# Other places in the SP queue for the row store, the row loads and the clearing writes of a GRU stage

## The chip, the cores and the metric

One NeuronCore of a Trainium2 chip runs the whole program. The metric is the device time of one execution in microseconds (us). The kernel before takes 3860.84 us, the median of three runs (3859.69 to 3861.16). Engines are TensorE (PE, and PEld for its weight loads), VectorE (DVE), ScalarE (ACT), GpSimd (POOL) and SyncE (SP). SP computes nothing here; it waits on semaphores and issues DMA transfers, in program order.

## The reference, cut to what matters

The program is one block of a network: a GRU over time, a differential attention, a second attention and a mixture of experts. Only the GRU matters for this change:

```python
def cell(h, x):
    gi = x @ W_ih + b_ih
    gh = h @ W_hh + b_hh
    i_r, i_z, i_n = jnp.split(gi, 3, axis=-1)
    h_r, h_z, h_n = jnp.split(gh, 3, axis=-1)
    r = jax.nn.sigmoid(i_r + h_r)
    z = jax.nn.sigmoid(i_z + h_z)
    n = jnp.tanh(i_n + r * h_n)
    h_new = (1.0 - z) * n + z * h
    return (h_new, h_new)
```

It runs for 512 steps over a batch of 4 with a width of 512. The rows of `yk_dram` are used much later, by the experts: each expert scatters its outputs there, so the 24 MB must first be zero.

## The kernel before, in words

`gate_inputs_stage` computes, ahead of the recurrence, the input part of the gates (`gi`) for the first 32 steps, and of gate z for all steps. `gru_stage` then runs the 512 steps as 16 blocks of 32 steps (`NBL` = 16). While block `kb` runs, the input parts of gates r and n for block `kb + 1` are computed on the side, in `NG` = 8 groups, `c` = 0 to 7: groups 0 to 3 give gate r, groups 4 to 7 gate n. Four steps belong to each group. Ahead of each of these steps TensorE runs one of the group's four matmuls with 128 columns (line 373, tile `gru_pgi`), and then the step's own small matmuls (line 348). At a group's first matmul it waits for the group's weights (`weights_in`, line 370). All the work is in order on each engine, so a late weight holds up the step behind it as well.

SP feeds this. For each group it waits until the matmuls of the group ahead are done (`gi_psum`, line 271), and then issues `fill_weights`: 256 KB, SBUF to SBUF, into the tile `right` (groups 0 to 3) or `left` (groups 4 to 7). The tiles have one copy each, so the fill of a group can't be issued earlier. Behind the fill SP issues what else is due in that group:

- `store_r` (line 277): gate r's input part for the next block, 256 KB from `r_stage` to `rows_dram` in HBM. It waits for VectorE's `keep_r` (`gi_out`).
- `load_rows` (line 285): the rows of the next block come back from HBM, four transfers (`j` = 0 to 3) of 128 KB, each into four partitions, into that half of the double buffer `rows` which the running block does not read. ScalarE copies one row of it into PSUM at each step (line 400), and waits on `rows_in` before it starts on the next block's half.
- the clearing writes (line 299): 1 MB of zeros each, from one tile to `yk_dram`. 24 pieces cover it.

Nothing else but the queue's own order and these semaphores sets when a transfer starts. In the stage ahead, line 113 stores the gate inputs to `rows_dram` (256 KB each) and line 119 loads the four transfers of rows for the first block, back to back.

Of the kernel before, what the change touches and what calls it, by code (L numbers as in the profile page):

```python
# [15 lines left out]
P = 128  # L16
B, T, D = 4, 512, 512
KD = D // P
# [194 lines left out]
def gru_stage(nc, t, b_hh, next_weights):  # L213
# [8 lines left out]
    with ExitStack() as ctx:  # L222
        sem = ctx.enter_context(Sems(nc, "gru_"))

        def sb(name, shape):
            return ctx.enter_context(nc.sbuf_tensor("gru_" + name, shape, F32))
# [5 lines left out]
        NG, NBL = 2 * KD, T // 32  # L232
# [5 lines left out]
        zeros, r_stage = sb("zeros", [P, 1, D]), sb("r_stage", [P, D])  # L238
# [7 lines left out]
        zero_set, cleared = sem("zero_set"), sem("cleared")  # L246
# [16 lines left out]
        @block.sync  # L263
        def _(sp):
            sp.sem_inc(rows_in, 16 * KD)
            yk = t.yk_dram.rearrange("(n r p) d -> n p r d", r=4, p=P)
            pieces = CHOICES // (4 * P)

            def fill_weights(kb, c):
                if kb * NG + c > 0:  # L270
                    sp.wait_ge(gi_psum, kb * NG + c)
                to = right if c < KD else left
                sp.dma_start(to[:], wih[:, :, c * P:(c + 1) * P]).then_inc(weights_in, 16)

            def store_r(kb):
                sp.wait_ge(gi_out, kb * NG + KD + 1)
                sp.dma_start(t.rows_dram[kb + 1].rearrange("b t j f -> (b t) j f")[:, :, 0:P],
                             r_stage[:].rearrange("p (j f) -> p j f", j=KD)).then_inc(r_stored, 16)

            def load_rows(kb, js):  # L280
                sp.wait_ge(r_stored, 16 * (kb + 2))
                if kb > 0:
                    sp.wait_ge(rz_seeded, 32 * kb)
                for j in js:
                    sp.dma_start(t.rows[32 * j:32 * j + B, (kb + 1) % 2 * 32:(kb + 1) % 2 * 32 + 32, :],
                                 t.rows_dram[kb + 1][:, :, j, :]).then_inc(rows_in, 16)

            sp.wait_ge(zero_set, 1)
            for kb in range(NBL - 1):
                for c in range(NG):  # L290
                    fill_weights(kb, c)
                    if c == KD:
                        store_r(kb)
                    elif c == KD + 1:
                        load_rows(kb, (0, 1))
                    elif c == KD + 2:
                        load_rows(kb, (2, 3))
                    elif kb * KD + c < pieces:
                        sp.dma_start(yk[kb * KD + c], zeros[:].broadcast_to([P, 4, D])).then_inc(cleared, 16)
            sp.wait_ge(rows_in, 16 * KD * NBL)  # L300
            sp.sem_inc(rows_in, 16 * KD)

            sp.wait_ge(gi_psum, (NBL - 1) * NG)
            w = t.ahead2[:].rearrange("p (n c f) -> p n c f", n=3, c=KD)
            for n, W in enumerate(next_weights):
                for jj in range(KD):
                    sp.dma_start(w[32 * jj:32 * jj + 32, n, :, :],
                                 W.rearrange("(jj c i) n -> jj i c n", jj=KD, c=KD)[jj]).then_inc(ahead_in, 16)
            sp.wait_ge(ahead_in, 16 * 3 * KD)
            sp.wait_ge(cleared, 16 * pieces)  # L310
# [2228 lines left out]
```

## Time and profile before

| | us |
|---|---|
| median of three runs | 3860.84 |
| the profiled execution, its own time | 3860.84 |
| its span in the trace | 3859.1 |
| the recurrence, from step 0 to step 511 | about 147 to 1856 |

The profile gives the busy time of each engine, waits by the engine that released them, and the DMA transfers. "Landing" is the time from the issue of a transfer until its semaphore has its full count. "Granted clock" (PEclk) is the share of the full 2.4 GHz that TensorE got; the other level is 0.50, or 1.2 GHz. In a strip of 40 slices each digit or number is the mean of one slice.

### The profile page before, as it was taken

The numbers are of one execution on the slowest core, as the hardware profiler recorded it, in microseconds if no ns is written. First come the engines' busy times: TensorE is split into PE (matmuls) and PEld (weight loads), VectorE is DVE, ScalarE is ACT, GpSimd is POOL, SyncE is SP. The second block draws the span as 40 slices with busy tenths as digits, with TensorE's granted clock in tenths as the row PEclk, the third lists the DMA queues.
The fourth block names the chain that finished last, engine by engine and source line by source line (L and its number), as shares of the span: only waits on it lengthen the run. The fifth ranks groups of instructions, "written<-read, shape, count | busy, mean of one in ns | idle before, by whom it ended". The sixth has DMA issues, their size and how long they took to land. (4 is left out here: it accounts for less than half of the span.)

```text
span 3859.1 us, 151424 instructions
## 1 busy us (share of the span) xinstructions
PE 3552.8 (92%) x60904; PEld 2229.6 (58%) x60935; DVE 2140.5 (55%) x6360; ACT 1598.7 (41%) x4769; POOL 469.6 (12%) x973
## 2 busy tenths in 40 slices
PE   5899999999999999998799999968899998899999
PEld 2577777777777777776444444324433333455554
DVE  2355555555555555555477777744466666532228
ACT  0255555555555555554345445432344443321110
POOL 1000000000000000000122222200000000024430
PEclk8999999999999999999899999989999998999999
DMA  4222222211111111111111111010111111159987
GB/s 141 87 72 82 71 71 71 73 26 25 25 29 25 27 27 30 28 27 33 57 51 46 38 49 46 19 68 34 50 57 57 57 57 40 51 182 311 309 252 296
DMA packets 220453, 298.87 MB, mean 77 GB/s; under 512 B 19955, under 2 KB 159503, under 8 KB 216416
## 3 DMA queue, kind: packets, MB, share of 16 engines
q1 hardware_dynamic: 201536, 244.94, 20.5%
q10 hardware_dynamic: 8032, 25.70, 2.2%
q0 software_dynamic: 10816, 27.33, 2.2%
q8 instruction: 41, 0.67, 0.1%
q14 instruction: 28, 0.23, 0.0%
HBM read 156.83 MB, written 63.96 MB: 57 GB/s over the span
## 5 line engine op out<-in xcount | busy, mean ns | idle before, releaser
L348 PE MATMUL gru_prz<-ahead,h 128*4 128x160 f32 (+1 forms) x32768 | 1179.6, 273 | 36.7 <-DVE h L460 15.3
L348 PEld LDWEIGHTS gru_prz<-ahead,h 128*4 128x4 f32 x32768 | 718.0, 87 | 215.7 <-DVE h L460 113.0
L348 PE MATMUL gru_pn<-ahead,h 128*32 128x128 f32 x16384 | 636.1, 273 | 3.4 <-issue 3.4
L348 PEld LDWEIGHTS gru_pn<-ahead,h 128*32 128x32 f32 x16384 | 490.5, 110 | 38.4 <-issue 3.7
L437 DVE STREAM_TRANSPOSE gru_tr<-gru_prz 128x160 f32<-128x160 f32 x512 | 178.9, 349 | 386.4 <-PE gru_prz L348 386.4
L410 ACT ACTIVATE gru_d<-gru_narg 128x8 f32<-128x8 f32 (+1 forms) x1024 | 222.5, 217 | 274.9 <-DVE gru_narg L448 270.0
L325 POOL COPY gru_rd<-giT 128x16 f32 x512 | 110.7, 216 | 1565.3 <-DVE h L460 1565.3
L441 DVE STREAM_TRANSPOSE gru_tn<-gru_pn 128x32 f32<-128x32 f32 (+1 forms) x1024 | 194.9, 228 | 160.7 <-PE gru_pn L348 160.7
L977 DVE TENSOR_REDUCE da_mx<-da_ps 128x2 f32<-128x1024 f32 (+3 forms) x256 | 201.1, 816 | 131.8 <-PE da_ps L670 131.8
L460 DVE TENSOR_TENSOR_SCAN h<-gru_d,gru_rd 128x16 f32<-128x16 f32 (+1 forms) x1024 | 207.5, 203 | 112.5 <-ACT gru_rd L412 112.5
L406 ACT ACTIVATE gru_rd<-gru_tr 128x20 f32<-128x20 f32 x512 | 122.3, 239 | 343.3 <-DVE gru_tr L437 343.3
L373 PE MATMUL gru_pgi<-gru_right,gru_left 128*128 128x128 f32 x960 | 234.0, 326 | 31.2 <-issue 29.1
L884 ACT ACTIVATE da_probT<-da_ps 128x1024 f32<-128x1024 f32 (+3 forms) x256 | 169.4, 701 | 193.7 <-PE da_ps L691 193.7
L373 PEld LDWEIGHTS gru_pgi<-gru_right,gru_left 128*128 128x128 f32 x960 | 143.0, 188 | 119.6 <-issue 119.6
L400 ACT ACTIVATE gru_prz<-rows 128x256 f32 x512 | 198.5, 388 | 22.7
L601 POOL TENSOR_SCALAR_AFFINE_SELECT da_probT<-da_probT 128x256 f32<-128x256 f32 x256 | 141.8, 564 | 418.2 <-ACT da_probT L884 418.1
L398 ACT ACTIVATE gru_d<-h 128x16 f32<-128x16 f32 x512 | 120.7, 236 | 165.3 <-DVE h L460 165.3
L448 DVE TENSOR_TENSOR_SCAN gru_narg<-gru_tn,gru_rd 128x16 f32<-128x16 f32 (+1 forms) x1024 | 188.3, 203 | 0.0
L2149 PE MATMUL ex_pg<-ahead,ex_xT 128*128 128x384 f32 x512 | 175.9, 487 | 0.3 <-DVE ex_xT L2255 0.3
L1661 DVE TENSOR_REDUCE fa_mx<-fa_ps 128x2 f32<-128x1024 f32 x128 | 150.5, 1217 | 44.8 <-PE fa_ps L1480 44.7
L451 DVE STREAM_TRANSPOSE gru_tz<-gru_prz 128x96 f32<-128x96 f32 x512 | 144.7, 283 | 0.6 <-PE gru_prz L348 0.6
L1700 DVE TENSOR_TENSOR fa_total<-fa_total,fa_probT 128x2048 f32<-128x2048 f32 x48 | 109.9, 2290 | 55.1 <-ACT fa_probT L1601 55.1
(307 smaller groups left out, 4736.1 us busy)
## 6 DMA issues: line engine op xcount, KB each, us to landing
ahead<-in_L_ffn_gate_up_proj SPq DMA_DIRECT2D x64, 768.0 KB, 8.7
yk<-gru_zeros SPq DMA_DIRECT2D x29, 1024.0 KB, 5.0
ex_wd<-in_L_ffn_down_proj ACTq DMA_DIRECT2D x64, 384.0 KB, 7.7
ahead<-yk SPq DMA_DIRECT2D x16, 1536.0 KB, 9.6
gru_right<-ahead SPq DMA_DIRECT2D x60, 256.0 KB, 2.7
gru_left<-ahead SPq DMA_DIRECT2D x60, 256.0 KB, 2.7
ahead<-wide SPq DMA_DIRECT2D x15, 1024.0 KB, 4.7
ahead<-xnT SPq DMA_DIRECT2D x15, 1024.0 KB, 4.5
```

What stands on the lines that cost most here:

```text
L348: last = nc.tensor.matmul(rows(j), of(c), whh[:, c, j, cols], start=False, stop=True, skip_group_check=True)
L373: last = nc.tensor.matmul(pgi[:, 0:P], left[:, k, :], right[:, k, :], start=(k == 0), stop=(k == KD - 1))
L400: nc.scalar.activation(prz[:, 1 - par, R0:Z2], t.rows[:, bass.ds((s + 1) & 63, 1), :].rearrange("p o f -> p (o f)"), ACT.Copy).then_inc(rz ...
L410: nc.scalar.activation(d0[:, of, 2:4], narg[:, of, 3:4].broadcast_to([P, of.stop - of.start, 2]), ACT.Tanh).then_inc(tanh_done[n], 1)
L437: nc.vector.transpose(tr[:].rearrange("p c x -> p (c x)"), prz[:, par, R0:Z1]).then_inc(tr_done, 1)
L441: nc.vector.transpose(tn[:, cols], pn[:, par, cols]).then_inc(tn_done[n], 1)
L448: nc.vector.tensor_tensor_scan(narg[:, of, :].rearrange("p c o -> p (c o)"), tn[:, part.start * 32:part.stop * 32:2], rn[:, of, :].rearran ...
L460: nc.vector.tensor_tensor_scan(t.h[:].rearrange("p c x -> p (c x)")[:, part.start * 32:part.stop * 32:2], d0[:, of, :].rearrange("p c o -> ...
L884: nc.scalar.activation(probT[:, n % 2, 2 * part:2 * part + 2, n * P:T], ps[:, KBANK[2 * part]:KBANK[2 * part] + 2, n * P:T], ACT.Exp, scal ...
L977: nc.vector.tensor_reduce(mx[:, i, a, 2 * part:2 * part + 2], ps[:, bank:bank + 2, 0:(i + 1) * P], AX, ALU.max).then_inc(max_done, 1)
L1661: nc.vector.tensor_reduce(mx[:, i, 2 * half:2 * half + 2], ps[:, 2 * half:2 * half + 2, :], AX, ALU.max).then_inc(max_done, 1)
L2149: last = nc.tensor.matmul(pg[:, u % 2, 0:2 * I], xT[:, u % 2, k, :], wg[:, u, k, :], start=(k == 0), stop=(k == KD - 1))
```

## The change

`store_r` moves from group 4 to group 5. All four row loads are issued in group 6, where before two were issued in group 5 and two in group 6. The clearing writes are numbered anew: before, each of blocks 0 to 5 issued one in groups 0, 1, 2, 3, and blocks 0 to 4 one in group 7 (29 writes, five of which repeat a piece that another group writes too); now each group of blocks 1, 2 and 3 issues one, 24 in all, behind whatever else that group issues.

```diff
-            def load_rows(kb, js):
+            def load_rows(kb):
                 sp.wait_ge(r_stored, 16 * (kb + 2))
                 if kb > 0:
                     sp.wait_ge(rz_seeded, 32 * kb)
-                for j in js:
+                for j in range(KD):
                     sp.dma_start(t.rows[32 * j:32 * j + B, (kb + 1) % 2 * 32:(kb + 1) % 2 * 32 + 32, :],
                                  t.rows_dram[kb + 1][:, :, j, :]).then_inc(rows_in, 16)
...
             for kb in range(NBL - 1):
                 for c in range(NG):
                     fill_weights(kb, c)
-                    if c == KD:
+                    if c == KD + 1:
                         store_r(kb)
-                    elif c == KD + 1:
-                        load_rows(kb, (0, 1))
-                    elif c == KD + 2:
-                        load_rows(kb, (2, 3))
-                    elif kb * KD + c < pieces:
-                        sp.dma_start(yk[kb * KD + c], zeros[:].broadcast_to([P, 4, D])).then_inc(cleared, 16)
+                    if c == KD + 2:
+                        load_rows(kb)
+                    n = (kb - 1) * NG + c
+                    if 0 <= n < pieces:
+                        sp.dma_start(yk[n], zeros[:].broadcast_to([P, 4, D])).then_inc(cleared, 16)
```

The instructions of SP's queue in groups 4 to 7 of block 1, before (`gru_left` is the tile of the weights of groups 4 to 7, `gi_rows` is `rows_dram`, `yk` is what the clearing writes fill):

```order
L273 DMA gru_left<-ahead 128x4x128
L277 DMA gi_rows<-gru_r_stage 512x1x128
L273 DMA gru_left<-ahead 128x4x128
L285 DMA rows<-gi_rows 4x32x256 x2
L273 DMA gru_left<-ahead 128x4x128
L285 DMA rows<-gi_rows 4x32x256 x2
L273 DMA gru_left<-ahead 128x4x128
L299 DMA yk<-gru_zeros 128x4x512
```

And now, groups 4 to 7 of block 1 (block 1 is one of the three that carry the clearing writes):

```order
L273 DMA gru_left<-ahead 128x4x128
L298 DMA yk<-gru_zeros 128x4x512
L273 DMA gru_left<-ahead 128x4x128
L277 DMA gi_rows<-gru_r_stage 512x1x128
L298 DMA yk<-gru_zeros 128x4x512
L273 DMA gru_left<-ahead 128x4x128
L285 DMA rows<-gi_rows 4x32x256 x4
L298 DMA yk<-gru_zeros 128x4x512
L273 DMA gru_left<-ahead 128x4x128
L298 DMA yk<-gru_zeros 128x4x512
```

The four row loads now stand in a row between the fills of groups 6 and 7, and in block 1 a clearing write stands behind them. In block 0 SP's queue now reads as follows, and blocks 4 to 14 read the same, with no clearing write:

```order
L273 DMA gru_right<-ahead 128x4x128 x4
L273 DMA gru_left<-ahead 128x4x128 x2
L277 DMA gi_rows<-gru_r_stage 512x1x128
L273 DMA gru_left<-ahead 128x4x128
L285 DMA rows<-gi_rows 4x32x256 x4
L273 DMA gru_left<-ahead 128x4x128
```

No instruction moves on the other engines.

## Rows read from the trace of the kernel before

**Rows 1.** Page, part 2: granted clock in 40 slices of the span.
```profile
PEclk8999999999999999999899999989999998999999
```

**Rows 2.** Waits of TensorE, 135 to 1840 us: total us, times, longest us.
```profile
PE gru_pgi L373 <- DMA gru_left<-ahead: 1.2, 3, 0.4
```

**Rows 3.** Timeline of SP's queue, groups 5 to 7 of block 0: start, duration, instruction.
```profile
207.42 0.62 SPq L273 DMA_DIRECT2D gru_left<-ahead  x1
208.08 1.44 SPq L285 DMA_DIRECT2D rows<-gi_rows  x2
220.88 0.68 SPq L273 DMA_DIRECT2D gru_left<-ahead  x1
221.60 1.26 SPq L285 DMA_DIRECT2D rows<-gi_rows  x2
234.15 0.68 SPq L273 DMA_DIRECT2D gru_left<-ahead  x1
234.87 0.62 SPq L299 DMA_DIRECT2D yk<-gru_zeros  x1
```

**Rows 4.** Timeline of TensorE, first matmuls of groups 5 and 7; idle before, releaser.
```profile
210.64 0.48 PE L373 MATMUL gru_pgi<-gru_right,gru_left 128*128 128x128 f32 x2 [0.39 <-DMA gru_left<-ahead]
...
237.23 0.48 PE L373 MATMUL gru_pgi<-gru_right,gru_left 128*128 128x128 f32 x2 [0.24 <-issue]
```

**Rows 5.** Line 273 alone, the fill issued at 207.42 us.
```profile
  PE gru_pgi L373: 0.4, 1
...
DMA to landing us min/median/max: 2.9/2.9/2.9
```

**Rows 6.** DMA view, 207 to 221 us, 40 slices of 0.35 us: GB/s.
```profile
GB/s 0 0 0 23 23 293 282 183 67 41 41 50 32 23 26 23 29 26 26 20 26 26 29 23 26 32 23 26 26 23 15 9 6 6 9 3 0 0 0 0
```

**Rows 7.** Engines by stretch: busy us, granted clock, share of 16 DMA engines, GB/s.
```profile
210.00:217.50 7.50, 7.06 (x211) 5.60 (x201) 4.22 (x23) 3.87 (x16) 0.43 (x2) 1.00 0.27 29
```

**Rows 8.** Timeline of SP's queue in the stage ahead, 76 to 102 us.
```profile
78.08 2.72 SPq L119 DMA_DIRECT2D rows<-gi_rows  x4
80.85 20.96 SPq L113 DMA_DIRECT2D gi_rows<-gi_xin  x5
```

**Rows 9.** Line 113, stores issued from 80.5 to 81.5 us: durations, landing.
```profile
L113 SPq DMA_DIRECT2D gi_rows<-gi_xin x2: 562/2081/3600, 80.8 to 81.5; - x2
...
DMA to landing us min/median/max: 19.0/19.0/19.0
```

**Rows 10.** DMA issues of the whole span: count, KB each, median us to landing.
```profile
yk<-gru_zeros SPq DMA_DIRECT2D x29, 1024.0 KB, 5.0
...
gru_left<-ahead SPq DMA_DIRECT2D x60, 256.0 KB, 2.7
...
gi_rows<-gi_xin SPq DMA_DIRECT2D x17, 256.0 KB, 2.6
```

**Rows 11.** Timeline of VectorE in the stage ahead; idle before, releaser.
```profile
99.89 1.37 DVE L209 TENSOR_TENSOR gi_xin<-gi_pg,gi_rowb 128x512 f32<-128x512 f32 x2 [15.25 <-DMA gi_rows<-gi_xin]
```

**Rows 12.** Timeline of TensorE at the entry of the last block.
```profile
1753.05 0.86 PE L348 MATMUL gru_pn<-ahead,h 128*32 128x128 f32 x11 [3.40 <-issue]
```

**Rows 13.** Timeline of VectorE there: the last instruction of four steps.
```profile
1745.02 0.18 DVE L465 COPY wide<-h 128x16 f32 x1
1748.30 0.19 DVE L465 COPY wide<-h 128x16 f32 x1
1756.43 0.19 DVE L465 COPY wide<-h 128x16 f32 x1
1761.02 0.18 DVE L465 COPY wide<-h 128x16 f32 x1
```

**Rows 14.** Stretches around both idle times: columns as in rows 7.
```profile
1741.00:1749.00 8.00, 6.99 (x234) 5.64 (x236) 4.46 (x23) 4.46 (x19) 0.65 (x3) 1.00 0.87 198
...
1753.00:1758.00 5.00, 4.48 (x82) 3.27 (x86) 1.47 (x8) 1.48 (x6) 0.21 (x1) 0.50 0.67 138
1759.00:1767.00 8.00, 6.59 (x236) 5.35 (x228) 4.67 (x25) 4.18 (x18) 0.43 (x2) 1.00 0.00 0
```

**Rows 15.** The same columns, after the idle time in the stage ahead.
```profile
100.00:106.00 6.00, 5.36 (x28) 1.38 (x32) 1.26 (x2) 0.00 (x0) 0.00 (x0) 0.50 0.35 94
```

**Rows 16.** The same columns, a block with five clearing writes and one without.
```profile
246.40:353.10 106.70, 103.21 (x3152) 84.19 (x3143) 60.15 (x297) 55.08 (x224) 8.13 (x34) 1.00 0.25 76
...
779.80:886.50 106.70, 103.25 (x3150) 84.23 (x3142) 60.11 (x296) 55.15 (x225) 8.15 (x34) 1.00 0.12 27
```

## The prediction

> **What bounds the kernel now.** I read the strips of the page first. TensorE has nine tenths of its clock or more through the whole recurrence, slices 2 to 19 of 40 [rows 1], and 1.00 in the two blocks that I looked at more closely [rows 16]. The recurrence is a chain: a step takes 3.28 us from one last instruction to the next (1748.30 - 1745.02, [rows 13]), and PE is busy for 103 of the 106.7 us of a block [rows 16]. What counts is therefore not how much SP moves, but whether a transfer is late for TensorE, because TensorE runs the group matmul and the step's matmuls in one order and everything waits for the step.
>
> Next I listed what TensorE waits for in the recurrence. For the fills of `left` it waits three times in 60, 1.2 us in total, at most 0.4 us [rows 2]. So the fills are hidden now, but by how much? Block 0 shows it. The fill of group 7 is issued at 234.15 [rows 3], and the matmul that needs it starts at 237.23, 3.08 us later, held up by nothing but issue [rows 4]. A fill lands after 2.7 us [rows 10]. One that landed after 2.9 us already made TensorE wait: issued at 207.42, landed at 210.3, matmul at 210.64, so TensorE starts 0.3 us after the landing [rows 3 to 5]. There is practically no slack. A fill that comes later by some amount costs the recurrence that amount, in full.
>
> **What the row loads occupy.** The third view is the DMA one. After the fill has gone at up to 293 GB/s, the two row loads behind it crawl at 20 to 30 GB/s, and the last bytes move in the slice that ends at 219.6 (36 slices of 0.35 us from 207) [rows 6]. While they crawl, 0.27 of the 16 DMA engines is busy, that is about four engines [rows 7]. Two row loads issued at 208.08 thus occupy four engines until 11.5 us later. The next fill is issued 12.8 us after them (220.88): the present order just fits.
>
> (The Trainium skill, page "DMA: Bandwidth & Descriptors", section "Why a DMA increments its semaphore by 16 and not by 1", says that such a transfer is split over the largest number of engines up to 16 that divides the slowest dimension of both sides. The row loads have 4 there, the fills 128; the trace's 0.27 agrees.)
>
> Do four loads take twice as long, and does a transfer behind them wait? The stage ahead holds exactly this case. Line 119 issues the same four row loads at 78.08, and right behind them line 113 issues a store of 256 KB at 80.85 [rows 8]. Such a store lands after 2.6 us as a rule, this one after 19.0 us [rows 9, 10]: at 99.85, that is 21.8 us after the first row load was issued. VectorE, which needed its buffer, stood still for 15.25 us until 99.89 [rows 11].
>
> (The same page, in "Two DMAs through the same engine are not ordered", says that descriptors start in order but are pipelined, so that a later one may finish before an earlier. Taken by itself this would let a fill overtake the row loads, and the sum below would be near zero. The 19.0 us say that it does not get past them. By its word "start in order" the trace agrees.)
>
> **The change part by part.**
>
> *Row loads, all four in group 6 (15 blocks).* In block 0 they are issued from 221.60 on. The fill of group 7 is issued at 234.15 as before, because it depends only on group 6's matmuls, whose fill stands ahead of the row loads. It now stands behind four loads instead of two. By the stage ahead it lands 21.8 us after 221.60, at 243.4, and TensorE starts 0.3 us later, at 243.7 instead of 237.23. The stall is 6.4 us. Nothing hides it: step 28 of the block is queued behind the group matmul on TensorE, and VectorE, ScalarE and GpSimd all wait for that step. Lower bound: four loads are 512 KB (0.524 MB), which at the crawl of 26 GB/s [rows 6] take 20.2 us, 1.6 us less than 21.8, so a stall of 4.8. Upper bound: the fill goes behind all of them undiminished, another 0.5, so 6.9. I take 6.4, since its row is the very same sequence. 15 x 6.4 = 96 us.
>
> *TensorE's clock after each stall.* This is a second cost, with its own row. At the entry of the last block TensorE stands idle for 3.40 us [rows 12], and the granted clock then is 0.50 until about 1758.5, before it is 1.00 again [rows 14]. The two steps there take 8.13 and 4.59 us (1756.43 - 1748.30, 1761.02 - 1756.43, [rows 13]); less two normal steps, 6.56, that is 6.16 us too long, and less the idle 3.40 us it leaves 2.76 us for some 5.5 us at the low level. The 15.25 us wait in the stage ahead was likewise followed by 6 us at 0.50 [rows 15]. The new stall of 6.4 us is longer than the 3.40 us that were enough, so I expect the low level after each one. 15 x 2.75 = 41 us. Bounds: half as long at the low level gives 1.4, and 6.5 us at the same rate 3.3.
>
> *Clearing writes.* In blocks 0 to 5 they cost nothing now: the block from 246.4 with five of them and the one from 779.8 with none show PE busy for the same 103.2 us in 106.7 [rows 16]. They are hidden since they go out behind a fill, and have landed after 5.0 us, long before the next. Five fewer of them and none in block 0 therefore gain nothing, and in groups 0 to 5 and 7 of blocks 1 to 3 they stay hidden (in group 5 `store_r`, 256 KB, stands ahead, and both are through in about 8 us of 13.3). Only the one of group 6 loses its cover: on the four slow engines it stands behind the row loads and ahead of group 7's fill. Its price: 1024 KB land in 5.0 us, 256 KB in 2.7 [rows 10], so 768 KB cost 2.3 us and 1024 KB 3.1 us. Three blocks, 9 us (bounds 0, if it fits into the gaps of the row loads, and 3 x 3.6 = 11, see the next part).
>
> *The SP queue itself.* With the four row loads out, an issue of SP took 3.6 us instead of 0.56 in the stage ahead [rows 9]. In the changed kernel the clearing write of group 6 would be held like this, from 2.7 us after the first row load to 6.3 us after it, still well ahead of the fill of group 7, which comes 12.5 us after it. Cost nothing; the three occurrences are in the upper bound above.
>
> *`store_r`, one group later; no row loads in group 5.* `store_r` now finds its semaphore set, and nobody waits for it but `load_rows` a group (13.3 us) later; it lands within 3 us. The row loads must be in before the next block: they end about 22 us after 221.60, at 243.5, and the next block begins near 247 before the stall, so with it 9 us later. Zero. Fills of group 5 were late twice or so by up to 0.4 us [rows 2]; removing row loads behind them gains at most 1.2 us.
>
> **Sum.** 96 + 41 + 9 = 146 us onto the profiled execution, whose own time of 3860.84 us is also the median of the runs: 4007 us, 3.8% slower.
>
> **The rivals.**
>
> A, the stall without the clock. The four slow engines hold the fill, but the granted clock stays at 1.00 or recovers at once. For it: the clock stays at 1.00 in a whole block although PE is idle for a little in every step [rows 16]. Against it: 3.40 us were enough [rows 12, 14]. 96 + 9 = 105, 3966 us.
>
> B, not slower: the fill of group 7 isn't held up. The mechanism would be that row loads and fill share the four engines by turns and not one behind the other, or that the loads for `j` = 2, 3 use other engines than those for `j` = 0, 1. It decides at one point: row loads gone, or passed, 15.2 us after the first issue, since the fill has to be in by 236.9 (2.75 us after 234.15). For it: two loads are gone after 11.5 us, and no row of the recurrence shows four. Against it: the 19.0 us, in which the same four loads were not passed. Price zero, less up to 1.2 us of waits for fills that go: 3860 us.
>
> C, dearer: the held issues of SP ([rows 9]) reach the fills, or a stall brings the low clock back for longer, so that each block loses 6.9 + 3.3 us and more: 15 x 10.2 + 11 = 164, from 4025 us upwards.
>
> **How the numbers follow.** The forecast gets 0.78, A 0.10, B 0.04, C 0.08. The predicted time is the forecast's, 4007 us. Its own low end is 15 x (4.8 + 1.4) = 93, or 3954; its high end is C's 4025. From 3955 to 4028 the range takes in A and the near end of C. Within 0.2%, 8 us, is about what a measurement of this kernel can tell from no change. Slower by more than that is everything but B and a little doubt: 0.95. B's 3860 counts as the same: 0.04. Faster by more than 8 us has no mechanism here, as nothing that is removed is on the path: 0.01.
>
> **What would show it.** The line 373 should wait for `gru_left` about 15 times for some 6.4 us each, about 100 us in all, where it is 1.2 now, with the fill of group 7 landing near 9 us after issue in blocks 0 and 4 to 14, and near 12 in blocks 1 to 3, while all others stay at 2.7. The granted clock of a block should fall from 1.00 to about 0.97, and the steps behind each stall should take over 4 us. The landings of the clearing writes in group 6 should be far above 5.0. If group 7's fills land in 2.7 us, the argument from the stage ahead is wrong; if they are late but all steps behind them take 3.3 us, the clock term is.

## The result, and the profile after

| | median, us | ratio to before |
|---|---|---|
| before | 3860.49 | |
| changed | 4010.15 (4008.31 to 4016.02) | 1.0391 [1.0372, 1.0408] |

Both medians are of four runs. The change makes the kernel 3.9% slower, by about 150 us. The profiled execution has a span of 4008.1 us. Its recurrence runs from 147.4 to 2005.6 us, before from 148.2 to 1856.2, so the loss of about 150 us lies in it whole.

TensorE's waits from 135 to 2000 us in the changed kernel (total us, times, longest), to be set beside [rows 2]:

```profile
PE gru_pgi L372 <- DMA gru_left<-ahead: 123.7, 17, 10.4
```

SP's queue in groups 6 and 7 of block 0, to be set beside [rows 3]. The fill of group 6 is followed by all four row loads, and the fill of the next block's group 0 follows that of group 7 only 22.7 us later:

```profile
220.16 0.62 SPq L273 DMA_DIRECT2D gru_left<-ahead  x1
220.81 2.67 SPq L285 DMA_DIRECT2D rows<-gi_rows  x4
233.43 0.68 SPq L273 DMA_DIRECT2D gru_left<-ahead  x1
256.14 0.67 SPq L273 DMA_DIRECT2D gru_right<-ahead  x1
```

The landing of the fill issued at 233.43, and the matmul that needs it (beside [rows 4, 5]):

```profile
DMA to landing us min/median/max: 9.7/9.7/9.7
```
```profile
243.48 0.79 PE L372 MATMUL gru_pgi<-gru_right,gru_left 128*128 128x128 f32 x2 [7.21 <-DMA gru_left<-ahead]
```

The fill lands at 243.1 and TensorE starts 0.3 us behind it, 10.05 us after the issue; it was 3.08 before. The stall of this block is 7.0 us. The DMA view of 220 to 248 us, in slices of 0.7 us, shows why (GB/s):

```profile
GB/s 0 0 269 141 61 34 26 25 25 26 26 28 23 26 26 26 41 57 23 26 26 193 79 71 25 21 22 31 25 25 27 34 7 0 0 0 0 0 0 0
```

From slice 6 on everything crawls at about 26 GB/s, as in [rows 6] but twice as long. At slice 21 (234.7 us) the fill comes, at 193 GB/s: some 70% of its bytes pass within 2 us, about the share of the twelve engines that carry no row load. The crawl then goes on to slice 32 (243 us), and only there is the rest of the fill done.

The clock, by stretches of the changed kernel (columns as in [rows 7]). The first three belong to block 0, the next two begin when TensorE resumes behind the stalls of blocks 5 and 1. The last two are stretches as long as one block: one from the end of block 4's stall into that of block 5, one around block 1's stall. Taken over the whole of blocks 4 and 1, the granted clock is 0.96 and 0.94.

```profile
235.00:243.40 8.40, 1.27 (x56) 1.02 (x46) 1.81 (x9) 1.72 (x7) 0.21 (x1) 0.70 0.43 40
243.40:248.50 5.10, 5.02 (x82) 3.66 (x86) 0.56 (x3) 0.24 (x1) 0.00 (x0) 0.50 0.00 0
248.50:256.00 7.50, 7.37 (x226) 5.90 (x214) 4.31 (x24) 3.85 (x16) 0.43 (x2) 0.99 0.00 0
...
834.80:839.10 4.30, 4.30 (x63) 3.03 (x66) 0.35 (x1) 0.24 (x1) 0.00 (x0) 0.50 0.00 0
362.20:368.00 5.80, 5.80 (x98) 4.17 (x98) 1.02 (x5) 0.68 (x3) 0.00 (x0) 0.50 0.05 20
...
717.00:833.00 116.00, 105.53 (x3136) 85.42 (x3136) 60.17 (x296) 55.08 (x224) 8.14 (x34) 0.97 0.13 25
339.00:458.00 119.00, 105.89 (x3140) 85.66 (x3136) 60.06 (x297) 55.00 (x224) 8.15 (x34) 0.94 0.32 95
```

Behind each of the 15 stalls TensorE works at 0.50, for 3.5 (block 11) to 5.8 us (block 1), and then at full clock again. The last instructions of steps 27 to 29 in block 0 give the price; below them stand those of steps 27 and 28 in the kernel before:

```profile
237.30 0.18 DVE L464 COPY wide<-h 128x16 f32 x1
250.16 0.18 DVE L464 COPY wide<-h 128x16 f32 x1
253.45 0.18 DVE L464 COPY wide<-h 128x16 f32 x1
...
238.02 0.18 DVE L465 COPY wide<-h 128x16 f32 x1
241.49 0.18 DVE L465 COPY wide<-h 128x16 f32 x1
```

Step 28 takes 12.86 us. In block 0 of the kernel before the same step took 3.47. Of the 9.4 us too long, 7.0 are stall (7.21 us idle, less the 0.24 us that stood there before, [rows 4]) and 2.4 are the low clock. Step 29 already takes 3.29 us: the low clock is paid within the step of the stall.

In block 1 a clearing write stands between the row loads and the fill. SP's queue, then the landing of the fill issued at 349.49, then the landings of all 24 clearing writes:

```profile
336.22 0.63 SPq L273 DMA_DIRECT2D gru_left<-ahead  x1
336.97 2.66 SPq L285 DMA_DIRECT2D rows<-gi_rows  x4
339.67 0.51 SPq L298 DMA_DIRECT2D yk<-gru_zeros  x1
349.49 0.69 SPq L273 DMA_DIRECT2D gru_left<-ahead  x1
...
DMA to landing us min/median/max: 12.3/12.3/12.3
...
DMA to landing us min/median/max: 4.9/5.0/17.3
```

The fill lands after 12.3 us and not after about 10; in blocks 2 and 3 it is 12.9 and 13.0. The clearing write itself, issued at 339.67, took 17.2 us, as did its two fellows in blocks 2 and 3; nearly all the others took 5.

### The profile page after: what moved, and what is told of

It is laid out like the page before. It is cut to its first block and busy times, and to the rows that moved or that the text cites. A ratio compares the mean times of both kernels' runs of the same rounds, so it can differ in the third digit from the quotient of the medians.

```text
span 4008.1 us, 151405 instructions
## 1 busy us (share of the span) xinstructions
PE 3581.1 (89%) x60904; PEld 2244.2 (56%) x60935; DVE 2139.7 (53%) x6360; ACT 1598.7 (40%) x4769; POOL 470.0 (12%) x973
## 5 line engine op out<-in xcount | busy, mean ns | idle before, releaser
L347 PE MATMUL gru_prz<-ahead,h 128*4 128x160 f32 (+1 forms) x32768 | 1197.3, 276 | 37.1 <-DVE h L459 15.3
L347 PE MATMUL gru_pn<-ahead,h 128*32 128x128 f32 x16384 | 646.3, 276 | 3.2 <-issue 3.2
L372 PE MATMUL gru_pgi<-gru_right,gru_left 128*128 128x128 f32 x960 | 238.4, 331 | 150.7 <-DMA gru_left<-ahead 123.7
L399 ACT ACTIVATE gru_prz<-rows 128x256 f32 x512 | 198.6, 388 | 22.7
```

The costliest lines, as they stand in the source:

```text
L347: last = nc.tensor.matmul(rows(j), of(c), whh[:, c, j, cols], start=False, stop=True, skip_group_check=True)
L372: last = nc.tensor.matmul(pgi[:, 0:P], left[:, k, :], right[:, k, :], start=(k == 0), stop=(k == KD - 1))
L399: nc.scalar.activation(prz[:, 1 - par, R0:Z2], t.rows[:, bass.ds((s + 1) & 63, 1), :].rearrange("p o f -> p (o f)"), ACT.Copy).then_inc(rz ...
```

## The experiments

All were timed in four groups, each against the kernel before on the same chip. Its median was 3865.65 us for the first four runs below; 3862.43 for the write to 128 partitions, the read in one piece, the first row loads on ScalarE's queue and the first row loads apart; 3860.39 for the target partitions 32 apart, the strided targets in the stage ahead and `W_hh` on ScalarE's queue; and 3864.05 for the changed kernel with the repair. A loss or gain is always taken against the median of its own group.

### All four row loads in group 6, nothing else

```diff
                     if c == KD:
                         store_r(kb)
                     elif c == KD + 1:
-                        load_rows(kb, (0, 1))
+                        pass
                     elif c == KD + 2:
-                        load_rows(kb, (2, 3))
+                        load_rows(kb, (0, 1, 2, 3))
```

> The kernel before with one edit: all four row loads are issued in group 6. Store and clearing writes stay as before. Theory (the four loads hold the fill of group 7 on the four engines they use, and the clock falls afterwards): all of the loss of the changed kernel but the part that its clearing writes add. There, the twelve blocks without clearing writes lost 9.4 us each; 15 x 9.4 = 141, so about 4001 us, with the fill of group 7 landing near 10.3 us after issue in all 15 blocks. Rival (the clearing writes, now one in each of 24 groups in a row, or the later store carry a good part of the loss): below 3950 us.

Measured: 4004.09 us, ratio 1.0359 [1.0342, 1.0376]. TensorE's waits:

```profile
PE gru_pgi L373 <- DMA gru_left<-ahead: 114.4, 17, 8.3
```

138 us of the 150 are the move of two row loads by one group. The rival is out. Of the 12 us that are left, some 10 are the clearing writes behind the row loads, three blocks at 3.2 us, as worked out further down.

### Clearing writes alone

```diff
-                    elif kb * KD + c < pieces:
-                        sp.dma_start(yk[kb * KD + c], zeros[:].broadcast_to([P, 4, D])).then_inc(cleared, 16)
+                    n = (kb - 1) * NG + c
+                    if 0 <= n < pieces:
+                        sp.dma_start(yk[n], zeros[:].broadcast_to([P, 4, D])).then_inc(cleared, 16)
```

> The kernel before with one edit: in blocks 1, 2 and 3 each group issues one clearing write, none elsewhere. Row loads stay two in group 5 and two in group 6. Theory: a clearing write costs only where it stands between row loads and the next fill. Two loads end about 11.9 us after their first issue, 12.6 us after the fill of their group; a clearing write behind them takes 3.1 us more on the slow engines, to 15.7, and the next fill lands some 0.5 us behind, at 16.2 us where TensorE can wait until 15.9. So 0.3 to 0.9 us in six groups (5 and 6 of three blocks): 2 to 5 us, about 3864 us. Rival (24 MB of writes in three blocks weigh on the recurrence by their bandwidth): the steps of blocks 1 to 3 become longer in all groups, and the loss is 10 us or more.

Measured: 3861.73 us, ratio 0.9989 [0.9979, 0.9998]. TensorE's waits for `left`, and the landings of the clearing writes:

```profile
PE gru_pgi L374 <- DMA gru_left<-ahead: 1.0, 2, 0.7
...
DMA to landing us min/median/max: 4.9/5.0/12.9
```

Clearing writes behind two row loads land after up to 12.9 us, yet no fill is late by it: of the two waits the one of 0.7 us lies in block 0, which has no clearing write, the other is 0.3 us, and group 7 of blocks 1 to 3 takes 13.27 to 13.35 us. My 2 to 5 us were too much, the median is even 3.9 us below. Adding the clearing's full 3.1 us to the row loads' time overstates; that part of the clearing runs while the row loads crawl would explain it, but isn't shown. The rival, a cost by bandwidth, is out: 24 pieces in three blocks cost nothing that shows.

### One row load in group 5, three in group 6

```diff
                     elif c == KD + 1:
-                        load_rows(kb, (0, 1))
+                        load_rows(kb, (0,))
                     elif c == KD + 2:
-                        load_rows(kb, (2, 3))
+                        load_rows(kb, (1, 2, 3))
```

> The kernel before with one edit: one row load in group 5 and three in group 6. This separates the stall from the clock. Three loads end some 17.2 us after their first issue, so the fill of group 7 lands about 5.2 us after issue and TensorE starts 2.5 us late. Theory: the stall is proportional to the loads; if 2.5 us of stall leave the clock at 1.00, the loss is 15 x 2.5 = 38 us, 3899 us; if the clock falls as it does behind the long stall, 2.2 us more in each block, 3931 us. Rival (no order on the engines, the loss has to do with four transfers being out at once): no loss, 3860 us.

Measured: 3903.21 us, ratio 1.0092 [1.0075, 1.0109]. The waits, then the stretches around the stalls of blocks 0, 1 and 13, then the ends of steps 27 and 28 in blocks 0 and 1:

```profile
PE gru_pgi L373 <- DMA gru_left<-ahead: 37.9, 18, 2.7
...
237.00:242.00 5.00, 4.41 (x125) 3.59 (x129) 1.81 (x9) 1.17 (x6) 0.17 (x1) 1.00 0.30 116
345.00:350.00 5.00, 3.58 (x58) 2.48 (x62) 0.30 (x2) 0.68 (x3) 0.21 (x1) 0.66 0.48 185
1657.00:1664.00 7.00, 6.53 (x104) 4.66 (x108) 1.38 (x7) 0.80 (x4) 0.00 (x0) 0.52 0.00 0
...
236.17 0.18 DVE L465 COPY wide<-h 128x16 f32 x1
241.79 0.18 DVE L465 COPY wide<-h 128x16 f32 x1
344.97 0.18 DVE L465 COPY wide<-h 128x16 f32 x1
352.13 0.18 DVE L465 COPY wide<-h 128x16 f32 x1
```

Here stall and clock come apart. In block 0 the clock stays at 1.00 and step 28 takes 5.62 us, 2.2 too long: the bare stall. In block 1 the fill is late by about the same, the clock falls, and the step takes 7.16 us. The trace shows such a fall in 5 of the 15 blocks (1, 6, 9, 13 and 14): there step 28 takes 6.94 to 8.72 us, in the ten others 5.24 to 5.96. So the clock is a cost of its own, here of 1.5 us in block 1 and 2.8 in block 13. A stall of about 2.2 us does not always bring it, while the stalls of 7 us and more brought it 15 times in 15. Among the short ones the length does not decide: the clock fell behind 2.12 us of idle time in block 9 and stayed at 1.00 behind 2.74 in block 4. What does decide stays open.

The loss of 38 us is the first of the two numbers expected, but by luck: the trace has some 33 us of stalls (15 of 2.2, not of 2.5) and 9 us of low clock.

### The same bytes in 16 transfers

```diff
                 for j in range(KD):
-                    sp.dma_start(t.rows[32 * j:32 * j + B, (kb + 1) % 2 * 32:(kb + 1) % 2 * 32 + 32, :],
-                                 t.rows_dram[kb + 1][:, :, j, :]).then_inc(rows_in, 16)
+                    for b in range(B):
+                        sp.dma_start(t.rows[32 * j + b:32 * j + b + 1, (kb + 1) % 2 * 32:(kb + 1) % 2 * 32 + 32, :],
+                                     t.rows_dram[kb + 1][b:b + 1, :, j, :]).then_inc(rows_in, 16)
```

(and the counts of `rows_in` times four)

> The changed kernel with one edit: the 512 KB of row loads of group 6 are issued as 16 transfers of 32 KB, each into a single partition, in place of four transfers of 128 KB into four partitions each. Bytes, packets of 1 KB and place in the queue are the same. Theory (the loads are slow since each transfer uses only as many DMA engines as it has partitions, four): a transfer into one partition is split over its 32 rows and can use 16 engines, so the crawl goes, the loads are gone before the fill of group 7, and the time is that of the kernel before, 3860 us, if SP's 16 issues (about 10 us at 0.65) fit into the group's 13.3 us. Rival 1 (the loads are slow by bytes or by the destination's few partitions): still about 4010 us. Rival 2 (one partition means one engine, one after the other on the same one): far slower than 4010 us.

Measured: 4002.13 us, ratio 1.0351 [1.0333, 1.0368]. SP's queue, the DMA view of 220 to 248 us (share of the 16 engines in tenths, GB/s), and TensorE's waits:

```profile
219.86 10.15 SPq L287 DMA_DIRECT2D rows<-gi_rows  x16
...
DMA  2932131159999999999999999999920000000000
GB/s 84 289 63 75 48 45 51 47 47 45 37 26 28 28 26 48 31 25 25 29 26 21 29 26 28 29 28 24 146 45 0 0 0 0 0 0 0 0 0 0
...
PE gru_pgi L375 <- DMA gru_left<-ahead: 108.1, 26, 8.5
```

This run took my theory of the four engines down. All 16 engines are occupied (0.9), and together they still move 26 GB/s. The number of engines was a sign of the crawl, not its cause; rival 1 stands, with a loss of 136 us in place of 150. For the stretch up to slice 9 the rate is near 47 GB/s, while SP's issuing paces it; what lets the first packets through faster than the rest stays open.

### Read the same, write to 128 partitions

```diff
+        spread = sb("spread", [P, KD, 2 * P])
...
-                    sp.dma_start(t.rows[32 * j:32 * j + B, (kb + 1) % 2 * 32:(kb + 1) % 2 * 32 + 32, :],
-                                 t.rows_dram[kb + 1][:, :, j, :]).then_inc(rows_in, 16)
+                    sp.dma_start(spread[:, j, :],
+                                 t.rows_dram[kb + 1][:, :, j, :].rearrange("b t f -> (b t) f")).then_inc(rows_in, 16)
```

> The kernel with all four row loads in group 6 (and nothing else changed), with one edit: each of the four loads reads the same 128 KB of HBM in the same 1 KB pieces, but writes them to 128 partitions of a spare tile in place of four partitions of the rows tile. It leaves out that the gate inputs of blocks 1 to 15 reach the rows tile. Issuing 16 small loads in place of four kept the whole loss, at 0.6 us a packet on all 16 engines, so the number of engines isn't what limits; open is which end does. Theory (writing into the few partitions is the limit): the crawl at 26 GB/s goes, the loads are gone within some 5 us, the fill of group 7 lands after 2.7 us, and the time is that of the kernel before, about 3861 us. Rival (reading 1 KB pieces from HBM is the limit): still near 4004 us.

Measured: 3862.93 us, ratio 1.0001 [0.9991, 1.0012]. The DMA view of 220 to 234 us in slices of 0.35 us, and the landings of the 60 loads:

```profile
GB/s 0 221 290 219 312 252 234 199 299 211 12 0 0 0 0 0 0 0 0 0 0 0 0 0 0 0 0 0 0 0 0 0 0 0 0 0 0 0 0 203
...
DMA to landing us min/median/max: 2.4/2.5/2.7
```

The same reads run at 200 to 300 GB/s when they are written to 128 partitions (the first slices also hold the fill of group 6, issued at 219.14). These loads use more engines than four as well, but the run with 16 transfers had 16 engines busy and stayed at 26 GB/s. The limit is the writing end.

### Read in one piece, write to the same four partitions

```diff
-        t.rows_dram = nc.dram_tensor("gi_rows", (T // 32, B, 32, KD, 2 * P), F32, kind="Internal").ap()
+        t.rows_dram = nc.dram_tensor("gi_rows", (T // 32, KD, B, 32, 2 * P), F32, kind="Internal").ap()
...
-                                 t.rows_dram[kb + 1][:, :, j, :]).then_inc(rows_in, 16)
+                                 t.rows_dram[kb + 1][j]).then_inc(rows_in, 16)
```

> The kernel with all four row loads in group 6 (and nothing else changed), with one edit: the buffer in HBM has j outermost, so that each load reads 128 KB in one piece, 32 KB for each partition, in place of 1 KB pieces 4 KB apart; the stores write 512 B pieces further apart. Targets are the same four partitions. Theory (the limit is the write into few partitions): the crawl at about 26 GB/s stays, fill of group 7 near 10 us, 4004 us. Rival (the limit is reading in 1 KB pieces): loads are gone in time, 3861 us.

Measured: 3993.97 us, ratio 1.0339 [1.0318, 1.036]. TensorE's waits:

```profile
PE gru_pgi L373 <- DMA gru_left<-ahead: 105.5, 30, 7.1
```

The counterpart: the reading end was made easy, in pieces of 32 KB for each partition, and the loss stays, 131.5 us where it was 138.4. The fill of group 7 in block 0 landed after 9.2 us.

### The same loads with target partitions 32 apart

```diff
-                    sp.dma_start(t.rows[32 * j:32 * j + B, (kb + 1) % 2 * 32:(kb + 1) % 2 * 32 + 32, :],
-                                 t.rows_dram[kb + 1][:, :, j, :]).then_inc(rows_in, 16)
+                    sp.dma_start(t.rows[j:P:32, (kb + 1) % 2 * 32:(kb + 1) % 2 * 32 + 32, :],
+                                 t.rows_dram[kb + 1][j].rearrange("t j f -> j t f")).then_inc(rows_in, 16)
```

(on the kernel with all four loads in group 6)

> The kernel with all four row loads in group 6 (and nothing else changed), with one edit: the four loads carry the same 512 KB cut the other way. Each takes one batch entry for all four j, so that its four target partitions lie 32 apart (0, 32, 64, 96 plus the entry) in place of side by side. Four engines, 1 KB pieces, place in the queue and result are the same. Loads into 128 partitions were fast, into four neighbours slow on four and on 16 engines alike. Theory 1 (neighbouring partitions share one narrow way in): with targets 32 apart the loads run up to four times as fast, are gone before the fill of group 7, and the time is that of the kernel before, about 3861 us. Theory 2 (each single partition is the limit, at a quarter of 26 GB/s): the crawl stays, 4004 us.

Measured: 3860.82 us, ratio 1.0001 [0.9992, 1.0011]. SP's queue in group 6 and the DMA view of 220 to 234 us, slices of 0.35 us:

```profile
219.04 2.29 SPq L285 DMA_DIRECT2D rows<-gi_rows  x4
...
GB/s 293 199 59 91 94 64 56 50 56 53 56 59 47 56 50 50 56 56 50 53 53 47 53 53 53 53 50 44 26 9 0 0 0 0 0 0 0 249 285 337
```

The whole loss is gone with the cut of the loads alone. The crawl is at 53 GB/s, twice and not four times 26, and all four loads are through by 230.5, 11.5 us after the first issue. Theory 2 is out. Theory 1 holds, with half the factor it allowed: the four partitions of a load go as fast as two independent ways in would let them. Which of the four share one, no run here shows.

(The Trainium skill, page "SBUF — State Buffer", section "Door 1: The DMA port swizzle (why `[64,N]` ≈ `[32,N]`)", gives the way in by bits of the partition number: bits 4 to 2 and bit 6 choose one of 16 ports of 27.2 GB/s each, bit 5 and the lowest two do not. Four neighbouring partitions are then one port, 27.2 GB/s, and 0, 32, 64, 96 are two, 54.4 GB/s. The traces agree with 26 and 53.)

### The changed kernel with that one repair

```diff
-                for j in range(KD):
-                    sp.dma_start(t.rows[32 * j:32 * j + B, (kb + 1) % 2 * 32:(kb + 1) % 2 * 32 + 32, :],
-                                 t.rows_dram[kb + 1][:, :, j, :]).then_inc(rows_in, 16)
+                for b in range(B):
+                    sp.dma_start(t.rows[b:P:32, (kb + 1) % 2 * 32:(kb + 1) % 2 * 32 + 32, :],
+                                 t.rows_dram[kb + 1][b].rearrange("t j f -> j t f")).then_inc(rows_in, 16)
```

> The changed kernel itself, all its edits in place, with the one repair: the four row loads of group 6 are cut by batch entry, so that their target partitions lie 32 apart. Theory: row loads gone within some 5 us of their last issue, so neither they nor the clearing write behind them reach the fill of group 7; of the 150 us of loss nothing stays, 3861 us, at most 3 us more where a clearing write and the loads together are still out in blocks 1 to 3. Rival (the clearing writes or the later store have a cost of their own that the long stall has hidden): 3866 us or more.

Measured: 3863.64 us against 3864.05 us, ratio 0.9997 [0.9987, 1.0007].

```profile
PE gru_pgi L372 <- DMA gru_left<-ahead: 2.0, 4, 0.7
```

Of 123.7 us of waits 2.0 are left, and no fill lands later than 3.2 us after its issue. The row loads were not gone within 5 us of their last issue, as I had expected, but some 9 us later, still ahead of the fill of group 7. The new places of the store and of the clearing writes cost nothing by themselves that a measurement to 0.1%, some 4 us, can see.

### The stage ahead: the first row loads on ScalarE's queue

Edit: in `gate_inputs_stage` the loop of line 119 is issued by ScalarE behind its four activations.

```diff
+            act.wait_ge(zero_set, 2)
+            act.wait_ge(stored[0], 16)
+            act.wait_ge(stored[1], 16)
+            for j in range(KD):
+                act.dma_start(t.rows[32 * j:32 * j + B, 0:32, :], t.rows_dram[0][:, :, j, :]).then_inc(first_in, 16)
```

> The kernel before with one edit in the stage ahead of the recurrence: the four first row loads are issued by ScalarE's queue, and SP's queue holds only the stores. This tells the order within a queue from the engines' capacity. Theory (a transfer waits for what stands ahead of it in its own queue on each engine): the store issued next by SP is no longer behind the loads and lands in 3 to 6 us in place of 19.0, VectorE's wait of 15.25 us goes, and with TensorE's low clock behind it the program gains 10 to 17 us: 3844 to 3851 us. Rival (what is full is the engine or the path to the partitions, whoever issued): the store still lands after 15 us or more, no gain, 3861 us.

Measured: 3857.04 us, ratio 0.9985 [0.9976, 0.9995]. ScalarE's queue, the landings of the five stores issued from 78 to 100 us, and VectorE's wait (beside [rows 11]):

```profile
78.21 3.53 ACTq L177 DMA_DIRECT2D rows<-gi_rows  x4
...
DMA to landing us min/median/max: 2.8/9.1/14.8
...
99.78 1.29 DVE L209 TENSOR_TENSOR gi_xin<-gi_pg,gi_rowb 128x512 f32<-128x512 f32 x2 [8.06 <-DMA gi_rows<-gi_xin]
```

The 2.8 us belong to the store issued at 78.0, ahead of the first row load, and say nothing. The four behind it took 8.4, 14.8, 11.8 and 9.1 us. The last three of them land between 99.7 and 100.9, as do the stores that the shared queue held (99.9 to 101.2). So a queue of their own did not free them: something that both queues share holds them. That it is the DMA engines, held by the slow writes, is likely and not shown.

VectorE's wait is halved, 8.06 for 15.25 us, since one store got in after 8.4 us. That store was issued at 78.9, though, when one row load was out and the second followed at 79.5; in the next run, stores behind a single row load of their own queue take up to 6.5 us. It came ahead of the other loads in time, so this run does not show that the order within a queue is a part of the hold-up. The theory's 3 to 6 us missed, and so did the rival's 15 us and more for that store. A second queue is no cure: the gain is 5 us.

### The stage ahead: the first row loads apart

```diff
-                if q == 2:
-                    sp.wait_ge(stored[0], 16)
-                    sp.wait_ge(stored[1], 16)
-                    for j in range(KD):
-                        sp.dma_start(t.rows[32 * j:32 * j + B, 0:32, :], t.rows_dram[0][:, :, j, :]).then_inc(first_in, 16)
+                if q in (2, 6, 10, 14):
+                    if q == 2:
+                        sp.wait_ge(stored[0], 16)
+                        sp.wait_ge(stored[1], 16)
+                    j = q // 4
+                    sp.dma_start(t.rows[32 * j:32 * j + B, 0:32, :], t.rows_dram[0][:, :, j, :]).then_inc(first_in, 16)
```

> The kernel before with one edit in the stage ahead of the recurrence: of the four first row loads one each is issued behind the stores 2, 6, 10 and 14, not all behind store 2. Theory: one load holds its four engines for 6 to 7 us, which the three store buffers cover (a store follows every 3.5 us), so VectorE's wait of 15.25 us goes, and 10 to 17 us are gained: 3844 to 3851 us, better than both kernels. Rival (the stage has another limit close behind, or each load still stalls VectorE for a few us): gain under 5 us.

Measured: 3849.45 us, ratio 0.9962 [0.9948, 0.9976]. VectorE's waits from 60 to 140 us (40.1 us, 3 times, in the kernel before):

```profile
DVE gi_xin L210 <- DMA gi_rows<-gi_xin: 25.8, 2, 25.5
```

The wait of 15.25 us is gone and 13 us are gained, as expected. This is faster than both kernels.

### The stage ahead: strided targets there too

Edit: as the run with target partitions 32 apart, and line 119 cut in the same way.

> As the run with targets 32 apart, and the four loads in the stage ahead of the recurrence are cut the same way, back to back behind the third store as before. By theory 1 the store behind them no longer takes 19.0 us, VectorE's wait of 15.25 us goes, and the time is about 3848 us, that of the run with the first loads spread over the stores (3849.5 us). By theory 2 near 4004 us.

Measured: 3850.74 us, ratio 0.997 [0.9959, 0.998].

```profile
DVE gi_xin L209 <- DMA gi_rows<-gi_xin: 30.2, 3, 23.4
```

Most of the same gain by another way, 10 us for 13, with all four loads still back to back. Less the first wait of 23.4 us, some 7 us of waiting stay here where 15 were: twice the rate halves the hold-up. The wait was expected to go whole, and that missed.

### The stage ahead: W_hh on ScalarE's queue

Edit, on the kernel with the first row loads apart: the 64 loads of `W_hh` (line 104) move from SP's queue, ahead of the stores, to ScalarE's, behind its activations.

```diff
-            sp.wait_ge(w_spread, 3 * KD)
+            act.wait_ge(w_spread, 3 * KD)
...
-                        sp.dma_start(whh[32 * jj:32 * jj + 32, c, j, :, :], rows[:, c, j, :, :]).then_inc(whh_in, 16)
+                        act.dma_start(whh[32 * jj:32 * jj + 32, c, j, :, :], rows[:, c, j, :, :]).then_inc(whh_in, 16)
```

> The kernel with the first row loads spread over the stores (3849.5 us), with one edit: the 64 loads of W_hh are issued by ScalarE's queue, behind its four activations, and no longer by SP ahead of the first store. In the traces VectorE waits about 25 us (till 77.2 us) for the first store, which SP issues only once it has issued the 64 loads and 16 small ones. Theory (the wait is SP's queue of issues): the wait goes down to what is left by the 16 small loads, 5 us, and about 20 us are gained: 3830 us. Rival (TensorE or the loads' own traffic is next): gain under 8 us, or the recurrence starts later since W_hh arrives later on ScalarE's queue.

Measured: 3823.56 us, ratio 0.9909 [0.9892, 0.9925]. VectorE's waits from 20 to 136 us, and ScalarE's queue:

```profile
DVE gi_xin L210 <- PE gi_pg L157: 51.4, 17, 7.6
...
39.86 45.47 ACTq L178 DMA_DIRECT2D ahead<-in_L_cond_W_hh  x64
```

VectorE no longer waits for a store at all; the 64 issues take 45 us of a ScalarE that has nothing else to do there. At 37 us less than before, some 24 beyond the run that it builds on where 20 were expected, it is the fastest of all runs. It has nothing to do with the change: it came out of reading the stage that served as evidence.

## Why the prediction was right, and where it was not

The direction, the fill that is held up behind the row loads, the low clock after it and the total (4007 against 4010 us) came out. That the total is better than its terms is luck: the stall was put 16 us too low and the clock some 9 too high.

*The slack.* TensorE starts 0.3 us after a late landing (243.1 to 243.48), and a late fill is paid in full. As predicted.

*The stall of group 7, predicted at 6.4 us.* It was 7.0 in block 0 and 7.5 on average in the twelve blocks without clearing writes: their group 7 takes 22.7 us in place of 13.3, and 2.0 of the 9.45 us are the clock, below. So this term was 15 x 6.4 = 96 and should have been some 112. It was carried over from the stage ahead, where the store was in 21.8 us after the first load's issue; in block 0 here it takes 243.1 - 220.8 = 22.3, in block 5 more (landing after 10.4 us in place of 9.7); what adds this is not shown. It lay outside even the upper bound of 6.9: the row of another stage gave the size to within a fifth, not to a tenth.

*The clock, predicted at 2.75 us for each stall.* It fell behind all 15 stalls, but full clock was back after 3.5 to 5.8 us, where 5.5 had been seen once. The whole of it falls in step 28, which takes 5.9 us without the stall; the steps after it take 3.29, not over 4. It costs 2.4 us in block 0, 2.0 on average in the twelve blocks, 2.7 in the other three: about 32 us and not 41. One row at one place is a sample of one; the run with three loads in group 6 has both kinds of block and shows the two costs apart.

*The clearing write of group 6, predicted at 3.1 us in each of three blocks.* Blocks 1 to 3 lose 12.7 us each, the others 9.45, so 3.2, of which 2.5 are stall and 0.7 the longer low clock. Right in size. The same reasoning put 2 to 5 us on the run with the clearing writes alone, and there nothing was late.

*SP's issues.* The clearing write of group 6 was to be held by SP for 3.6 us, as a store in the stage ahead was. It wasn't: its issue took 0.51 us, and none of the 24 took more than 0.66. The prediction had put no cost on it, so the time doesn't show this miss.

*What costs nothing.* Clearing writes elsewhere, the later store, five writes fewer: the repaired kernel's ratio of 0.9997 shows that together they are worth less than some 4 us in either direction. The last block's entry, which the sum left alone, came out 1.2 us cheaper.

Together: 12 x 9.45 + 3 x 12.7 - 1.2 = 150 us.

*What the prediction had wrong in kind.* It took the four occupied engines [rows 7] for the cause of the crawl. They aren't. With 16 engines on the same partitions the crawl is the same (26 GB/s, engines 0.9 busy), with the four loads on partitions 32 apart it is 53 GB/s on four engines, and with 128 partitions it is gone. The slow thing is the way into neighbouring partitions. That 70% of the fill pass at once and the rest only as the crawl ends fits a fill that is held on those four engines, but they are not why the loads are slow. The time came out all the same, since it was read from rows with the same target partitions. Of the advice that would have followed, more engines would have failed; where the bytes go was the point.

*The rivals.* A, no loss of clock, is out by the 0.50 behind every stall. B, no hold-up, is out by 9.7 us where 2.7 were. Nor did a queue of their own let the later stores of the stage ahead past the loads. C wanted 10.2 us in each block: its longer stall came (7.5 us where it put 6.9), but neither a dearer low clock nor held issues, and twelve blocks lose 9.45.

## What to carry to other kernels

Before transfers are bunched in a queue, find the tightest deadline behind them: here a fill with practically no slack stood behind loads that took 11.5 us in pairs, in a gap of 12.8, and two more loads turned that into 7 us or more of stall and 2 or more of low clock, in each of 15 blocks. A transfer is not priced by its bytes: look at the GB/s while it runs alone, and if it crawls, ask how many independent partitions it writes before asking for more engines or queues. And a stage that already holds the new sequence back to back is good evidence: here it gave the size of the stall to within some 15%. It is also worth repairing.

## What the runs showed of the hardware that was not expected

- Writes into four neighbouring partitions run at 26 GB/s whether 4 or 16 DMA engines carry them; into partitions 0, 32, 64, 96 (plus the batch entry) at 53; the same reads into 128 partitions at 200 to 300.
- Such slow writes hold up transfers of another queue too: stores on SP's queue, issued while the loads ran on ScalarE's, took 8.4 to 14.8 us, and 16.1 to 19.0 when they shared the queue.
- After a stall of about 2.2 us TensorE's clock stayed at 1.00 in 10 blocks of 15, after stalls of 7 us and more it was at 0.50 in 15 of 15, for 3.5 to 5.8 us of renewed work.
